# Token pairs turned and summed per weight load, block-diagonal projections, and a new plan of the front

**Trace summary.** How to read it: one execution, slowest core, us unless ns; L and a number is a source line. 1 busy time by engine, 2 the same in 40 slices (tenths; PEclk the granted TensorE clock), 3 DMA queues, 4 the chain that set the end, 5 groups by cost and what they waited for, 6 DMA issues and landing times.

```text
span 317.8 us, 7389 instructions; the slowest of 8 cores (308.3 to 317.8 us)
## 1 busy us (share of the span) xinstructions
PE 243.9 (77%) x2874; PEld 178.8 (56%) x2874; DVE 198.0 (62%) x600; ACT 167.4 (53%) x272; POOL 91.1 (29%) x99
## 2 busy tenths in 40 slices
PE   0464688659988978759896986788769899899792
PEld 0021236336757544324696875576548887787692
DVE  0020325719789999984543788697666644766874
ACT  1010224618778999989722655435525554554451
POOL 7000221515378755694020073001022000001010
PEclk9976999979999997996775599555556999999998
DMA  6999999920000284200313000000000000000000
GB/s 154 262 245 222 221 224 217 217 57 5 19 21 10 49 280 139 74 0 2 134 29 106 2 3 0 2 1 0 0 1 2 0 2 1 3 0 2 0 11 9
DMA packets 11538, 21.67 MB, mean 68 GB/s; under 512 B 7264, under 2 KB 8560, under 8 KB 10352
## 3 DMA queue, kind: packets, MB, share of 16 engines
q1 hardware_dynamic: 11504, 21.20, 27.3%
HBM read 19.75 MB, written 0.39 MB: 63 GB/s over the span
## 4 chain that ended last, share of the span: by engine, by line
PE 41%; DVE 18%; DMA 15%; issue 10%; ACT 9%; POOL 5%; SPq 1%; POOLq 0%; DVEq 0%; ACTq 0%
DMA IMAGES<-in_x 15%; PE PS L1394 9%; PE PS L1127 6%; PE PS L1383 4%; ACT XT L1106 3%; POOL XT L1071 2%; PE PS L494 2%; PE PS L1141 2%; PE PS L942 2%; PE PS L873 2%; DVE HO L1437 1%; PE PS L1170 1%; PE PS L666 1%; DVE XS L543 1%; PE PS L1543 1%
## 5 line engine op out<-in xcount | busy, mean ns | idle before, releaser
L1394 PE MATMUL PS<-p_w,BIG 128*128 128x128 f32 x352 | 62.5, 307 | 6.3 <-ACT BIG L1412 2.3
L1394 PEld LDWEIGHTS PS<-p_w,BIG 128*128 128x128 f32 x352 | 52.7, 214 | 11.0 <-ACT BIG L1412 8.7
L1412 ACT ACTIVATE BIG<-PS,p_b 128x256 f32<-128x256 f32 x88 | 40.2, 473 | 31.2 <-PE PS L1383 30.2
L1383 PE MATMUL PS<-XS,WSPLIT 128*128 128x256 f32 x176 | 44.0, 350 | 2.2 <-DVE XS L543 2.2
L1106 ACT ACTIVATE BIG<-BIG 128x1408 f32<-128x1408 f32 (+3 forms) x22 | 34.8, 1595 | 6.9 <-DVE BIG L1071 5.7
L1106 ACT ACTIVATE XT<-XT 128x1408 f32<-128x1408 f32 (+3 forms) x22 | 34.4, 1595 | 3.4 <-DVE XT L1071 3.2
L1071 DVE TENSOR_TENSOR BIG<-p_w,PS 128x1024 f32<-128x1024 f32 (+4 forms) x33 | 33.1, 1045 | 0.6 <-PE PS L1127 0.5
L1383 PEld LDWEIGHTS PS<-XS,WSPLIT 128*128 128x128 f32 x176 | 29.9, 221 | 5.2 <-DVE XS L543 2.2
L1071 POOL TENSOR_TENSOR XT<-p_w,WORK 128x640 f32<-128x640 f32 (+3 forms) x17 | 25.0, 1477 | 22.6 <-PE PS L1127 22.6
L873 PE MATMUL PS<-IMAGES,p_rowmap 112*32 112x448 f32 x112 | 16.5, 719 | 18.8 <-DMA IMAGES<-in_x 18.8
L1127 PE MATMUL PS<-XT,p_w 128*32 128x64 f32 (+7 forms) x512 | 22.3, 313 | 9.9 <-issue 5.7
(11 more groups left out here) (253 smaller groups left out, 433.6 us busy)
## 6 DMA issues: line engine op xcount, KB each, us to landing
IMAGES<-in_x SPq DMA_DIRECT2D x7, 1568.0 KB, 23.1
p_w<-in_w SPq DMA_DIRECT2D x2, 1024.0 KB, 4.9
XT<-in_x SPq DMA_DIRECT2D x1, 1568.0 KB, 30.3
p_w<-in_w SPq DMA_DIRECT2D x2, 544.0 KB, 4.5
LNB<-XA SPq DMA_DIRECT2D x32, 32.0 KB, 9.2
p_w<-in_w SPq DMA_DIRECT2D x3, 256.0 KB, 4.1
p_w<-in_w SPq DMA_DIRECT2D x1, 512.0 KB, 5.6
p_w<-in_w SPq DMA_DIRECT2D x1, 288.0 KB, 5.1
```

The source lines that it names most:

```text
L1383: ins = nc.tensor.matmul(PS[:, ZBANKS[k % 3], 0:2 * GC], w1_part(n, low, c), XS[:, g, :], start=low == 0, stop=low == 1)
L1394: ins = nc.tensor.matmul(PS[:, YBANKS[Y_OF[k] % 2], block(j, P)], HB[:, k % 3, block(TI * (j % 2) + j // 2, P)], down_weights(n, c), start ...
L1412: nc.scalar.activation(HB[:, k % 3, :], PS[:, ZBANKS[k % 3], 0:2 * GC], GELU[n], bias=w[f"b1_{n}"][:, c:c + 1]).then_inc(s_hact, 1)
```

**Old kernel.**

- median of 3 runs: 319.61 us (317.16 to 320.78)
- the profiled execution: 319.63 us
- its span, slowest core (core 1): 317.8 us
- spans of the 8 cores: 308.3 to 317.8 us
- TensorE, matmul busy: 243.9 us (77%)
- VectorE busy: 198.0 us (62%)
- ScalarE busy: 167.4 us (53%)
- GpSimd busy: 91.1 us (29%)
- share of the chain that ended last: PE 41%, DVE 18%, DMA 15%, issue 10%, ACT 9%, POOL 5%

**Reference program.**

```python
def _L0_attn_ref(emb, w1, w2, w3, b3, w0):        # emb: 64 images x 64 tokens x 64 features
    u = jnp.einsum('lbe,fe->lbf', emb, w1)        # keys
    q = jnp.einsum('lbe,fe->lbf', emb, w2)        # queries
    c = jnp.einsum('lbe,fe->lbf', jnp.cumsum(emb, axis=0), w3) + b3
    gate = jax.nn.sigmoid(u[None, :, :, :] + (q + c)[:, None, :, :])
    scores = jnp.einsum('tibe,e->tib', gate, w0)
    scores = scores * causal[:, :, None]
    return jnp.einsum('tib,ibe->tbe', scores, emb)
...
h = _L0_tok_ref(x, L0_tok_W, L0_tok_b)
h = h + _L0_attn_ref(_layernorm(h, axis=-1), ...)
```

**Modification.** Two groups of tokens (128 features) become one weight load: a transpose gives their rows, a 128-wide matmul their sums, so rows lie in one bank and sums in the other. Keys are then projected by one 128x128 block-diagonal matmul, and queries by two that accumulate. The weights `bd` grow from 64 to 192 KB and live in a part of `w2_3` that is loaded later. The tables of the plan, which engine makes some copies and gate halves, and the slot of `centre_dve` are other ones.

```diff
@@ -75,7 +75,10 @@
                 continue
             if name == "tokW":
                 continue
+            if name == "bd":
+                continue
             w[name] = sb("p_" + name, list(ap.shape), ap.dtype)
+        w["bd"] = w["w2_3"][:, 8:14, :].rearrange("p (n two) e -> p n (two e)", n=3)
         WORK = sb("WORK", [P, 2560])
         w["tokW"] = WORK[:, 0:512]
         scratch = nc.dram_tensor("own_scratch", (2 * OI, NT, D), F32, kind="Internal").ap()
@@ -739,31 +742,31 @@
         FIRST_ITEM = [ITEMS.index((q, 0)) for q in range(NQ)] + [len(ITEMS)]
 
 
-        POOL_HALF = (0, 1, 0, 1, 1, 1, 0, 1, 0, 0, 1, 0, 0, 1, 1, 1, 1, 1, 1, 1, 0, 0, 1, 1, 0, 0, 1, 1, 0, 1, 1, 1, 0, 0, 0, 1,
-                    1, 1, 1, 1, 1, 1, 0, 1)
+        POOL_HALF = (0, 0, 0, 1, 1, 1, 0, 1, 1, 1, 1, 0, 0, 1, 1, 1, 1, 1, 1, 1, 0, 0, 1, 1, 1, 0, 0, 1, 0, 0, 1, 0, 1, 0, 0, 1,
+                    0, 1, 1, 1, 1, 1, 0, 1)
 
         POOLED = [sum(1 for y in range(x + 1) if POOL_HALF[y]) for x in range(len(ITEMS))]
 
 
-        TOK_FROM = (4, 9, 15, 18, 24, 27, 32, 37)
-        PREP_FROM = (5, 1, 2, 2)
-        ATTEND_FROM = (17, 5, 25, 12)
-        TOK_WAIT = (0, 0, 0, 1, 8, 0, 3, 0, 2, 0, 0, 0, 0, 0, 0, 0, 0, 0, 0, 0, 0, 0, 0, 0, 3, 0, 0, 0, 2, 0, 0, 2)
-        PREP_WAIT = (1, 0, 0, 0, 0, 1, 0, 1, 0, 1, 0, 0, 0, 0, 0, 0, 0, 0, 0, 0, 2, 0, 0, 0, 1, 0, 0, 0, 0, 0, 4, 0, 0, 0, 0, 0,
-                    2, 0, 0, 0)
-        ATTEND_WAIT = (0, 0, 0, 0, 0, 0, 0, 0, 3, 0, 0, 0, 0, 0, 0, 0, 0, 1, 1, 0, 3, 0, 0, 0, 0, 1, 0, 0, 0, 0, 0, 1, 2, 0, 1, 0,
-                    0, 1, 5, 0, 2, 1, 2, 0)
-        ITEM_WAIT = (5, 0, 0, 0, 1, 0, 0, 0, 0, 0, 0, 0, 0, 1, 0, 0, 0, 0, 0, 0, 0, 0, 2, 1, 1, 0, 5, 2, 0, 0, 0, 0, 0, 0, 0, 0,
-                    0, 0, 0, 0, 0, 2, 6, 0)
-
-        READY_AFTER = (8, 9, 9, 8)
+        TOK_FROM = (0, 9, 12, 18, 23, 27, 32, 37)
+        PREP_FROM = (1, 0, 0, 3)
+        ATTEND_FROM = (22, 11, 26, 16)
+        TOK_WAIT = (0, 1, 0, 1, 10, 0, 3, 0, 1, 0, 0, 1, 0, 0, 0, 0, 4, 0, 1, 0, 0, 0, 0, 0, 4, 0, 0, 0, 5, 0, 0, 2)
+        PREP_WAIT = (0, 0, 0, 0, 0, 1, 0, 1, 0, 2, 0, 0, 0, 0, 0, 0, 0, 0, 0, 0, 2, 0, 0, 0, 1, 0, 0, 0, 0, 0, 3, 0, 0, 0, 0, 0,
+                    2, 0, 1, 0)
+        ATTEND_WAIT = (0, 0, 0, 0, 0, 0, 0, 0, 3, 0, 0, 0, 0, 0, 0, 0, 0, 1, 1, 1, 2, 0, 0, 0, 0, 1, 0, 0, 0, 0, 0, 2, 5, 0, 2, 0,
+                    0, 0, 5, 0, 3, 0, 2, 0)
+        ITEM_WAIT = (4, 0, 0, 0, 1, 0, 0, 0, 0, 0, 0, 0, 0, 1, 0, 0, 0, 0, 1, 0, 0, 0, 0, 0, 4, 0, 7, 4, 0, 0, 0, 0, 0, 0, 0, 0,
+                    0, 0, 0, 0, 3, 2, 6, 0)
+
+        READY_AFTER = (8, 8, 9, 0)
 
         LOOK_DVE = 1
         LOOK_POOL = 2
 
-        ROWS_ON_ACT = (1, 1, 1, 1, 1, 0, 0, 1)
-        YT_ON_ACT = (1, 0, 0, 1, 0, 0, 0, 0)
-        ZS_ON_ACT = (0, 1, 0, 0, 0, 0, 1, 1)
+        ROWS_ON_ACT = (0, 1, 0, 0, 1, 1, 0, 1)
+        YT_ON_ACT = (1, 1, 0, 0, 0, 1, 0, 0)
+        ZS_ON_ACT = (1, 1, 0, 0, 0, 0, 1, 1)
         QS_ON_ACT = 0
 
         HIGH_EARLY = 0
@@ -970,27 +973,22 @@
                 pe.wait_ge(s_scoring, 16 * len(scoring))
             if q >= 2:
                 pe.wait_ge(s_xsum, q - 1)
-            for s8 in range(8):
-                o = slice((s8 % 4) * P, (s8 % 4) * P + P)
-                nc.tensor.matmul(PS[0:64, x + s8 // 4, o], XQ[q][:, s8, :], w["I"][:, :], start=True, stop=True)
-                ins = nc.tensor.matmul(PS[64:128, x + s8 // 4, o], XQ[q][:, s8, :], w["TRI"][:, :], start=True, stop=q == 0)
+            for sp in range(4):
+                pair = XQ[q][:, 2 * sp:2 * sp + 2, :].rearrange("p s e -> p (s e)")
+                nc.tensor.transpose(PS[:, x, block(sp, P)], pair, w["I"][:, :])
+                ins = nc.tensor.matmul(PS[:, x + 1, block(sp, P)], pair, w["TRI"][:, :], start=True, stop=q == 0)
                 if q >= 1:
-                    before = XQ[0] if q == 1 else XSUM
-                    ins = nc.tensor.matmul(PS[64:128, x + s8 // 4, o], before[:, s8, :], w["RUN"][:, :], start=False, stop=True)
+                    before = (XQ[0] if q == 1 else XSUM)[:, 2 * sp:2 * sp + 2, :].rearrange("p s e -> p (s e)")
+                    ins = nc.tensor.matmul(PS[:, x + 1, block(sp, P)], before, w["RUN"][:, :], start=False, stop=True)
             ins.then_inc(s_xt0, 1)
             yield 6
             pe.wait_ge(s_xi, q + 1)
-            xs = XIC[:, :, :].rearrange("p (sp two) m -> p two sp m", two=2)
+            xs = XIC[:, :, :].rearrange("p (of sp) m -> p of (sp m)", of=2)
             b = ring.claim(pe, ("u", 0, q), [(s_uc, q + 1)])
-            for two in range(2):
-                ins = nc.tensor.matmul(PS[64 * two:64 * two + 64, b, :].rearrange("p (sp m) -> p sp m", sp=4), w["bd"][0:64, 0, :],
-                                       xs[0:64, two], start=True, stop=True)
-            ins.then_inc(s_u, 1)
+            nc.tensor.matmul(PS[:, b, :], w["bd"][:, 0, :], xs[:, 0], start=True, stop=True).then_inc(s_u, 1)
             b = ring.claim(pe, ("q", 0, q), [(s_preA, FIRST_ITEM[q + 1]), (s_qs, q + 1)])
-            for two in range(2):
-                ins = nc.tensor.matmul(PS[64 * two:64 * two + 64, b, :].rearrange("p (sp m) -> p sp m", sp=4), w["bd"][:, 1, :],
-                                       xs[:, two], start=True, stop=True)
-            ins.then_inc(s_proj, 1)
+            nc.tensor.matmul(PS[:, b, :], w["bd"][:, 1, :], xs[:, 0], start=True, stop=False)
+            nc.tensor.matmul(PS[:, b, :], w["bd"][:, 2, :], xs[:, 1], start=False, stop=True).then_inc(s_proj, 1)
 
         def queries_copy(eng, copy, q):
             eng.wait_ge(s_proj, q + 1)
@@ -1274,7 +1272,7 @@
                 for thread in running:
                     thread.run(t)
 
-        CENTRE_AT = 3
+        CENTRE_AT = 10
 
         def front_dve(v):
             running = front_threads(v, tok_dve, prep_dve, attend_dve)
@@ -2155,8 +2153,10 @@
             tw[ro, co, s, s, :] = f["L0_tok_W"][m]
     a["tokW"] = tw.reshape(128, 512)
     a["tokb"] = rep(f["L0_tok_b"])
-    bd = np.zeros((128, 2, 64), np.float32)
-    bd[:64, 0], bd[:64, 1], bd[64:, 1] = (f["L0_attn_w" + c].T for c in "123")
+    bd = np.zeros((2, 64, 3, 2, 64), np.float32)
+    for two, n in np.ndindex(2, 3):
+        bd[two, :, n, two, :] = f["L0_attn_w" + "123"[n]].T
+    bd = bd.reshape(128, 3, 128)
     a["bd"] = bd
     a["b3"] = np.tile(f["L0_attn_b3"].reshape(-1, 1), (2, 1))
     w0 = np.zeros((128, 16, 32), np.float32)
```

**Outcome.** The edit saved 0.62% of the run time.

The changed kernel takes 315.24 us (median of 20 runs) where the kernel before took 316.9 us in the same comparison (20 runs). The ratio is 0.9938, 95% interval 0.9915 to 0.9961: about 2.0 us faster. Some executions of any kernel here run in a slower state; ratios leave them out and medians do not, so a ratio is not just the quotient of two medians. The profiled execution took 315.43 us; its slowest core is core 7.

A forecast was written before the change was run, and what follows sets the result against it. The prediction took the front, the first 152 us, to be bound first by the images and later by the gates. It took 3 us off for the plan and put 0.5 us on for the operations: 317.0 us, between 311.0 and 321.0.

The forecast's parts named there:

- The turn: Turning and summing a quarter, on the chain once, for quarter 1: 2.3 us instead of 3.65, 1.3 us less.
- The projections: Key and query projections at full width: 2.6 us against 2.0, two such stages on the chain, 1.2 us more.
- The sum of +0.5 us for the operations alone: In the front, the shorter turn, longer projections and larger weights together, without the new plan: about +0.5 us.
- The plan: New order: less ScalarE idle time in the last quarter, retimed waits around 85 to 128 us; 3 us off.
- The larger weights: Block-diagonal weights grow by 128 KB ahead of image 2: 0.6 us more at 228 GB/s.
- The way to a slower kernel: Larger load and wider query projection delay quarters 0 and 2, nothing won behind: 321.5 us; chance of over 1% slower 0.11.

**Why the prediction was right in its time and wrong in its parts.**

The forecast of 317.0 us (311.0 to 321.0), 0.8% below the 319.61 us it started from, held: 315.24 us, ratio 0.9938. (Its own sum, 319.61 less 3 plus 0.5, is 317.1.) Much of that is luck. Over 20 runs the kernel before took 316.9 us, so 317.0 us would have held with no gain at all; and the gain came by another way than the one for which it took off 3 us.

**The main cause.** Fewer and wider TensorE instructions let quarter 2 start sooner (the first half of the kernel works on four quarters of the images, 0 to 3, whose gates are made item by item), and only the new order lets the kernel keep that gain. Neither half of the change does it: the new matmuls under the old plan ran at 1.0008 of the time before, the new plan under the old matmuls at 1.0018, both together at 0.9938. Of the 2.0 us, 1.2 lie between quarter 0's masked scores and the last sigmoid (78.1 to 76.9 us, medians of the eight cores' own spans of it). That is the new plan under old matmuls (78.7 us) less what the new matmuls win there: 1.9 us ahead of quarter 2, whose first sigmoid came 20.0 us after those scores with the old matmuls and 18.1 us with the new. Doing quarter 2's turn twice moved that sigmoid by 2.2 us, as much as the turn grew, so TensorE's work sets this stretch; going back to the old number of turn instructions moved it by 1.3 us.

**The turn.** The prediction let the turning and summing of a quarter fall from 3.65 to 2.3 us. Right in size: 2.4 us. It was put at quarter 1; the turn on the chain was quarter 2's, counted from 0. What the step left out is the number of instructions: the changed program needs 112 fewer matmul records and one load of instructions less (22 packets on their DMA queue against 23). While quarter 0's gates were multiplied, TensorE stood idle with no visible releaser, and with the old number of turn instructions under the new plan a second stand of 0.3 to 1.4 us came on most cores ahead of image 6. Of the 1.9 us, 1.1 were there already at the third item of quarter 1, behind that stand. The other 0.8 came between that item and quarter 2's first sigmoid, where the turn is 1.3 us shorter and the projections 0.8 us longer; no run splits these.

The Trainium skill, "Runtime: NRT & Kernel Launch", section "Instruction fetch mechanics", says that a sequencer streams its instructions by DMA in blocks of 256 and that the cost is mostly hidden. The trace shows the instruction packets, and at 64 small matmuls and as many weight loads in 0.9 us it does not agree that the cost is hidden: the stand before was 3.2 to 6.1 us. That the stand is a wait for instructions is what the packets show: in the eight kernels traced, all 84 such stands ended 1.2 to 1.7 us after an instruction packet of 16 KB had landed. No run took the loads themselves away.

**The projections.** Keys and queries were to take 2.6 us instead of 2.0. Right in direction: 2.8 us. They cost something where it was not looked for: under the old plan VectorE waited 1.08 us or more instead of 0.33 for quarter 3's query projection, and this ate what the turn had won. The sum of +0.5 us for the operations alone agrees with the measured +0.1% (0.3 us, interval -0.2% to +0.4%), but as a win given back, not as a cost.

**The plan: the step that failed.** The new order was to take 3 us off, as if it stood alone, and alone it brought nothing (1.0018). The part of it that was named was wrong in sign: fewer first halves of items added on GpSimd in the last quarter were to end ScalarE's idle time. They made that quarter longer: with the old table of halves put back in the kernel after it took 30.4 us instead of 31.9, since the new table puts 2.0 us more work on VectorE. What the new plan did bring is quarter 2, 26.8 us instead of 27.3, where VectorE's wait for the query projection is gone.

**The larger weights.** 128 KB more ahead of image 2 were to cost 0.6 us. No run shows it: image 2 landed 8.2 us behind image 1 before (median; 7.4 to 10.0 over the cores) and 9.0 us after (7.7 to 10.5), but also 8.9 us with the new plan and the old, smaller weights. No run took the larger load away. The way to a slower kernel that the prediction named, with the gates of quarters 0 and 2 later and nothing won behind, did not come: from image 3 to quarter 0's masked scores it took 35.6 us against 35.4, and quarter 2 began 1.2 us sooner behind them.

**What was not forecast.** The first sigmoid came 5.3 us later, at no cost: TensorE stood 4 us less instead. And the time behind the last sigmoid fell from 165.2 to 164.4 us (medians). With the old table of GpSimd's halves put back in the kernel after it was 165.2 us again, so part of what the new table lost in quarter 3 came back there. On core 7, the slowest after, the half-speed stretch of TensorE's clock (1.2 of 2.4 GHz) began 0.8 us sooner after the last sigmoid and was as long. Keeping VectorE's small scalings clear of GpSimd's weight splits in the kernel before did not bring this (164.9 us, 162.8 to 166.3 over the cores). Whether and why the table moves the clock is open.

**What to carry to other kernels.**

Time a new operation and a new order apart and together, and align the cores' traces by an event: here each alone gave nothing, since the old order gave the win back at the next wait and the new order had put the old operation on the chain. A saving named by its time on the chain may be mostly its number of instructions: where an engine stands for nothing that the profile shows, look when the last packet of its instruction queue landed. Adds moved off an engine with idle time can still hurt if they land on one that feeds the chain.

**What the runs showed of the hardware.**

- TensorE went through 64 small matmuls and their weight loads in 0.9 us and then stood up to 6.1 us, until 1.2 to 1.7 us after the next 16 KB of its instructions had landed. In the changed kernel that work began 5.3 us later, the stand was 1.1 to 2.6 us, and nothing behind it came later.
- The time from the last sigmoid to the end was 162.4 to 164.6 us over the cores of the changed kernel and shortest where TensorE's half-speed stretch was broken by 3.4 us at full clock (162.4 to 164.1 us).
- VectorE's scalings of 128x64 took 0.70 to 0.77 us beside GpSimd's weight splits and 0.25 us clear of them. The Trainium skill, "SBUF — State Buffer", section "SBUF: two separate sides", says that a pair of ports shared by GpSimd and VectorE is an exclusive lock, which a GpSimd operation or a VectorE operation of certain kinds holds for its whole instruction, and the trace agrees: a split took about 0.7 us. Yet clearing the overlap changed the kernel by 0.15% (interval -0.6% to +0.3%), nothing that was resolved.
